# Running the second mixture's expert products inside the edge groups, with their outputs kept in DRAM

## The diff under test

The up and down products and the Gelus of one expert and one block are now a unit. There are 64 units. Three units (and the up products of a fourth) run ahead of the edge loop; in each of the first 60 groups (15 trips) TensorE does the down products of one unit and the up products of the next, ScalarE two Gelus, and VectorE adds the expert's bias to the unit's output and SyncE stores it in a DRAM buffer (256 KB a unit). The last down products follow the 15th trip, and the remaining trips have no units. The group's PSUM banks are rearranged to make room. Once the gates are known, VectorE weights the units' outputs, which are loaded back in 16 blocks of 1 MB through eight buffers, and the output is stored in four quarters.

```diff
+    NU = NBLK * E1
+    u_d = nc.dram_tensor("unit_out", (NU, P, BANK), F32, kind="Internal").ap()
...
+        HEAD = E1 - 1
+        MINTRIPS = T // GR
+        WITH = MINTRIPS - 1
+        assert GR == E1 and NU == GR * MINTRIPS
+        slots = [(featT[:, s * 4 * BANK:(s + 1) * 4 * BANK], f_in[4 + s], 16 * FT // FU) for s in range(4)] + \
+                [(at6[s], at_in[s], A6[s] + 16 * (NB * T // NS6)) for s in range(4)]
...
+            def store_unit(r, u):
+                sp.wait_ge(unit_kept, u + 1)
+                sp.dma_start(u_d[u], ubuf[r]).then_inc(unit_out[r], 16)
+
             for r in range(GR):
-                sp.dma_start(pt[:, r, :], groups[r]).then_inc(pt_in[r], 16)
-            with sp.Fori(0, trips) as i:
+                load_edges(r, r)
+            for u in range(HEAD):
+                store_unit(u % 2, u)
+            with sp.Fori(0, WITH) as i:
                 for r in range(GR):
                     sp.wait_ge(unpacked, i * GR + (r + 1))
-                    sp.dma_start(pt[:, r, :], groups[i * GR + (GR + r)]).then_inc(pt_in[r], 16)
-
-            sp.wait_ge(out_ready, 1)
-            sp.dma_start(out.rearrange("(t p) f -> p t f", p=P), resid[:, :, :]).then_inc(out_done, 16)
-            sp.wait_ge(out_done, 16)
+                    load_edges(r, i * GR + (GR + r))
+                    store_unit((r + HEAD) % 2, i * GR + (r + HEAD))
+            store_unit((NU - 1) % 2, NU - 1)
+            with sp.Fori(WITH, trips) as i:
+                for r in range(GR):
+                    sp.wait_ge(unpacked, i * GR + (r + 1))
+                    load_edges(r, i * GR + (GR + r))
+
+            for r in range(2):
+                sp.wait_ge(unit_out[r], 16 * (NU // 2))
+            for r in range(GR):
+                sp.wait_ge(pt_in[r], trips * 16 + (16 + PT0))
+                sp.sem_inc(sorting, 1)
+
+            def load_units(b):
+                to, loaded, _ = slots[b % 8]
+                sp.dma_start(to.rearrange("p (e w) -> p e w", e=E1), u_d[E1 * b:E1 * (b + 1)].rearrange("e p w -> p e w")).then_inc(loaded, 16)
+
+            for b in range(4):
+                load_units(b)
+            sp.wait_ge(weighed, 1)
+            for b in range(4, 8):
+                load_units(b)
+            outs = out.rearrange("(q t p) f -> q p t f", p=P, q=4)
+            for q in range(4):
+                sp.wait_ge(weighed, q + 2)
+                sp.dma_start(outs[q], resid[:, q * TB:(q + 1) * TB, :]).then_inc(out_done, 16)
+                if q < 2:
+                    for b in range(4 * (q + 2), 4 * (q + 3)):
+                        load_units(b)
+            sp.wait_ge(out_done, 64)
...
+            def keep_unit(r, e, u, stored):
+                dve.wait_ge(y_ready, u + 3)
+                if stored is not None:
+                    dve.wait_ge(unit_out[r], stored)
+                dve.sem_inc(sorting, 1)
+                dve.tensor_tensor(ubuf[r].rearrange("p (t f) -> p t f", t=SB4), ps[:, 7, :].rearrange("p (t f) -> p t f", t=SB4),
+                                  bc(b2rep[:, e, :], [P, SB4, P], 1), ALU.add).then_inc(unit_kept, 1)
+
+            for u in range(HEAD):
+                keep_unit(u % 2, u % E1, u, 16 * (u // 2) if u >= 2 else None)
...
+                take_sum(bk, i * GR + m, k + 5)
+                if units:
+                    u = m + HEAD
+                    keep_unit(u % 2, u % E1, i * GR + u, i * (8 * GR) + 16 * (u // 2))
+                dve.wait_ge(ez_ready, i * GR + (m + 1))
+                dve.tensor_tensor(vals[:, r, :, 0:HF].rearrange("p c (h e) -> p c h e", h=HEADS),
+                                  gt[:, m, :, 0:HF].rearrange("p c (h e) -> p c h e", h=HEADS),
+                                  vals[:, r, :, HF:TW].unsqueeze(3).to_broadcast([P, GRP, HEADS, EX]),
+                                  ALU.mult).then_inc(vals_ready, 1)
+
+            with dve.Fori(0, WITH) as i:
                 for m in range(GR):
-                    r = m % 2
-                    k = i * (5 * GR) + (5 * m + GR - 1)
-                    unpack((m + GR - 1) % GR, i * 16 + (16 * ((m + GR - 1) // GR + 1) + PT0), i * GR + (m + GR - 1))
-                    onehot((m + 1) % GR)
-                    bk = last_bucket(i * GR + m)
-                    dve.wait_ge(gathered[m], i * (16 * GRP) + (16 * GRP + GA0))
-                    dve.wait_ge(dst_ready, i * GR + (m + 1))
-                    pd = ps[:, 4 + r, 0:GRP * 8].rearrange("p (c k) -> p c k", k=8)
-                    dve.tensor_tensor(zt, gt[:, m, :, HF:TW], pd[:, :, 0:HEADS], ALU.add).then_inc(grp_c, 1)
-                    dve.wait_ge(grp_c, k + 2)
-                    dve.scalar_tensor_tensor(zt, zt, 0.2, zt, ALU.mult, ALU.max).then_inc(grp_c, 1)
-                    dve.wait_ge(grp_c, k + 3)
-                    dve.tensor_tensor(zt, zt, pd[:, :, HEADS:2 * HEADS], ALU.subtract).then_inc(grp_c, 1)
-                    dve.wait_ge(grp_c, k + 4)
-
-                    dve.tensor_scalar(zt, zt, 0.0, None, ALU.min).then_inc(z_ready, 1)
-                    take_sum(bk, i * GR + m, 1 - r, k + 5)
-                    dve.wait_ge(ez_ready, i * GR + (m + 1))
-                    dve.tensor_tensor(vals[:, r, :, 0:HF].rearrange("p c (h e) -> p c h e", h=HEADS),
-                                      gt[:, m, :, 0:HF].rearrange("p c (h e) -> p c h e", h=HEADS),
-                                      vals[:, r, :, HF:TW].unsqueeze(3).to_broadcast([P, GRP, HEADS, EX]),
-                                      ALU.mult).then_inc(vals_ready, 1)
-            take_sum(last_bucket(trips * GR), trips * GR, 1, trips * (5 * GR) + GR)
+                    group(i, m, True)
+            keep_unit((NU - 1) % 2, E1 - 1, NU - 1, 16 * ((NU - 1) // 2))
+            with dve.Fori(WITH, trips) as i:
+                for m in range(GR):
+                    group(i, m, False)
+            take_sum(last_bucket(trips * GR), trips * GR, trips * (5 * GR) + GR)
+            dve.sem_inc(weighed, 1)
...
-            dve.sem_inc(y_added, 2)
-            combine(E1, 0, 0)
-            dve.sem_inc(out_ready, 1)
+            for q in range(4):
+                for b in range(4 * q, 4 * q + 4):
+                    _, loaded, before = slots[b % 8]
+                    dve.wait_ge(loaded, before + 16 * (b // 8 + 1))
+                for e in range(E1):
+                    for b in range(4 * q, 4 * q + 4):
+                        for t in range(SB4):
+                            g = b * SB4 + t
+                            ins = dve.scalar_tensor_tensor(resid[:, g, :], slots[b % 8][0][:, e * BANK + t * P:e * BANK + (t + 1) * P],
+                                                           gates[:, g, e:e + 1], resid[:, g, :], ALU.mult, ALU.add)
+                    link(ins)
+                dve.sem_inc(weighed, 1)
...
+            def up1(u, b, e):
+                pe.wait_ge(hid_ready, u * C1 + 2)
+                for h in range(C1):
+                    pe.matmul(ps[:, 5 + h, :], w1bv[:, e, h * P:(h + 1) * P],
+                              featT[:, b * BANK:(b + 1) * BANK] if isinstance(b, int) else featT[:, bass.ds(b * BANK, BANK)],
+                              start=True, stop=True).then_inc(h_ready, 1)
+
+            def down1(u, r, e):
+                pe.wait_ge(hid_ready, u * C1 + (C1 + 2))
+                pe.wait_ge(unit_kept, u)
+                for t in range(SB4):
+                    for h in range(C1):
+                        ins = pe.matmul(ps[:, 7, t * P:(t + 1) * P], hid[r][:, h, t * P:(t + 1) * P], w2bv[:, e, h, :],
+                                        start=(h == 0), stop=(h == C1 - 1))
+                ins.then_inc(y_ready, 1)
+
+            pe.wait_ge(w1b_in, 48)
+            pe.sem_inc(hid_ready, 2)
+            up1(0, 0, 0)
+            for u in range(HEAD):
+                up1(u + 1, 0, u + 1)
+                down1(u, u % 2, u)
...
+            def group(i, m, units):
+                r = m % 2
+                bk = turned_edges((m + 1) % GR, i * GR + (m + 1), i * GR + (m + 2))
+                if units:
+                    down1(i * GR + (m + HEAD), (m + HEAD) % 2, (m + HEAD) % E1)
+                dst_side(1 - r, bk, i * GR + (m + 2))
+                if units:
+                    up1(i * GR + (m + HEAD + 1), i + 1, m)
+                pe.wait_ge(vals_ready, i * GR + (m + 1 + GR))
+                for q in range(GRP):
+                    ins = pe.matmul(ps[:, 4, 0:TW], oh[:, m, q, :], vals[:, r, q, :], start=(q == 0), stop=(q == GRP - 1))
+                ins.then_inc(sum_ready, 1)
+
+            pe.matmul(ps[:, 4, 0:TW], zeros_b[:, 0:P], zeros_b[:, 0:TW], start=True, stop=True).then_inc(sum_ready, 2)
+            dst_side(0, turned_edges(0, 0, 1), 1)
+            with pe.Fori(0, WITH) as i:
                 for m in range(GR):
-                    r = m % 2
-                    dst_side((m + 1) % GR, 1 - r, i * GR + (m + 1), i * GR + (m + 2))
-                    pe.wait_ge(vals_ready, i * GR + (m + 1 + GR))
```

(165 more changed lines are left out.)

1 line of the change is left out of this document (removed).

## What the kernel has to compute

```python
h = (x_flat @ W_gat).reshape(M, HEADS, NUM_EXPERTS)
e = leaky_relu(a_src[src] + a_dst[dst], negative_slope=0.2)
ee = jnp.exp(e - e_max[dst])
denom = jax.ops.segment_sum(ee, dst, num_segments=M)
msg = h[src] * (ee / (denom[dst] + 1e-16))[:, :, None]
agg = jax.ops.segment_sum(msg, dst, num_segments=M).reshape(M, HEADS * NUM_EXPERTS) + b_gat
scores = _layernorm(agg, ln_gamma, ln_beta).reshape(M, HEADS, NUM_EXPERTS).mean(1)
topk_s, topk_i = jax.lax.top_k(scores, TOP_K)
w = jax.nn.softmax(topk_s, axis=-1)
for ei in range(NUM_EXPERTS):
    g = jnp.where(topk_i == ei, w, 0.0).sum(-1)
    hh = gelu(x @ W1[ei] + b1[ei])
    out = out + g[..., None] * (hh @ W2[ei] + b2[ei])
```

## The kernel as it stood

| | value |
|---|---|
| busy share of the span | TensorE 85%, VectorE 57%, GpSimd 29%, ScalarE 23% |
| edge groups (start of the first gather to the last sum) | 3040 to 3462 us |
| gates (VectorE) | 3462 to 3495 us |
| expert products | 3495 to about 3750 us |
| store of the output | about 3755 to 3768 us |
| one load of ScalarE's table in the expert stage | 1283 ns |

### Profiler output for the unedited kernel

The page is one execution under the profiler, slowest core; times in us unless marked ns, Lnnn a source line. Parts: engine busy times, 40 slices in busy tenths (PEclk is TensorE's granted clock), DMA queues, the critical chain, the costliest instruction groups (busy, mean ns, idle before and its releaser), DMA issues.

```text
span 3768.3 us, 67738 instructions
## 1 busy us (share of the span) xinstructions
PE 3184.7 (85%) x24453; PEld 3037.0 (81%) x24454; DVE 2136.3 (57%) x3639; ACT 864.9 (23%) x1668; POOL 1111.3 (29%) x1038
## 2 busy tenths in 40 slices
PE   0387999999999998888559989989899868886898
PEld 0386999999999998887559989889899758786675
DVE  7988767632211111221359999999999533334432
ACT  4988211100000006555200000000000211111443
POOL 2000000067776774633300020020200057775000
PEclk9755999999999999989769999999999755555999
DMA  9899998998889977666338867767677221110001
GB/s 364 351 419 410 379 388 314 384 353 291 281 279 320 306 234 223 201 185 182 92 147 293 295 241 280 282 245 279 256 266 280 78 24 8 8 8 6 0 0 45
DMA packets 242206, 847.75 MB, mean 225 GB/s; under 512 B 57757, under 2 KB 123937, under 8 KB 154562
## 3 DMA queue, kind: packets, MB, share of 16 engines
q1 hardware_dynamic: 204866, 804.34, 59.6%
q0 software_dynamic: 31616, 23.40, 2.9%
q10 hardware_dynamic: 5632, 18.89, 1.3%
HBM read 807.22 MB, written 39.80 MB: 225 GB/s over the span
## 4 chain that ended last, share of the span: by engine, by line
PE 53%; issue 12%; DMA 11%; DVE 8%; POOL 7%; ACT 4%; SPq 2%; DVEq 1%; POOLq 0%; ACTq 0%; PEldq 0%
PE ps L1740 15%; PE ps L1539 14%; POOL work L696 7%; PE ps L1483 6%; DMA work<-in_adj 6%; DMA work<-in_adjT 3%; PE ps L1686 3%; PE ps L1701 3%; PE ps L1598 3%; PE ps L1586 3%; ACT work L1812 2%; DVE work L1223 2%; DMA work<-expert_weights 2%; PE ps L1757 1%; PE ps L1793 1%
## 5 line engine op out<-in xcount | busy, mean ns | idle before, releaser
L1740 PE MATMUL ps<-feat,work 128*128 x8192 | 939.5, 279 | 59.1 <-DVE work L1223 59.1
L1740 PEld LDWEIGHTS ps<-feat,work 128*128 128x128 f32 x8192 | 936.2, 196 | 62.9 <-issue 62.9
L1223 DVE SCALAR_TENSOR_TENSOR work<-work 128x2048 f32<-128x2048 f32 x256 | 594.3, 2336 | 17.9 <-DMA work<-in_adjT 14.1
L1539 PE MATMUL ps<-feat,work 128*128 (+1 forms) x5120 | 585.2, 278 | 10.2 <-DMA work<-in_adjT 10.1
L1539 PEld LDWEIGHTS ps<-feat,work 128*128 128x128 f32 x5120 | 583.5, 195 | 12.5 <-issue 11.2
L633 POOL DMA_INDIRECT sorted_edges<-gates x384 | 397.1, 1034 | 148.9 <-issue 129.9
L696 POOL DMA_INDIRECT work<-node_table,work x320 | 319.9, 1000 | 407.7 <-DVE work L1347 310.8
L1226 DVE TENSOR_SCALAR work<-work,fac 128x2048 f32<-128x2048 f32 x256 | 372.7, 1498 | 17.2 <-DMA work<-score_factors 16.6
L1812 ACT ACTIVATE work<-work 128x2048 f32<-128x2048 f32 x160 | 306.9, 1925 | 326.8 <-DMA work<-in_adj 326.8
L1483 PE MATMUL ps<-feat,work 128*128 x3072 | 347.9, 277 | 30.7 <-DMA work<-in_adjT 30.7
L1483 PEld LDWEIGHTS ps<-feat,work 128*128 128x128 f32 x3072 | 347.1, 194 | 31.8 <-issue 31.8
(11 more groups left out here) (362 smaller groups left out, 3530.7 us busy)
## 6 DMA issues: line engine op xcount, KB each, us to landing
work<-in_adjT SPq DMA_DIRECT2D x512, 1024.0 KB
work<-in_adj SPq DMA_DIRECT2D x160, 1024.0 KB, 10.1
work<-expert_weights SPq DMA_DIRECT2D x160, 322.0 KB, 3.5
expert_rows<-zeros_b SPq DMA_DIRECT2D x4, 2560.0 KB, 13.0
work<-expert_rows SPq DMA_DIRECT2D x40, 256.0 KB
expert_out<-work SPq DMA_DIRECT2D x40, 256.0 KB, 2.5
work<-score_factors ACTq DMA_DIRECT2D x8, 1024.0 KB, 9.6
sorted_edges<-gates POOLq DMA_INDIRECT x384
```

Source lines behind the costliest of these rows:

```text
L1223: dve.scalar_tensor_tensor(at6[r], at6[r], 0.0, prod[s], ALU.is_gt, ALU.mult).then_inc(e_ready, 1)
L1539: return pe.matmul(ps[:, kb + t // 4, (t % 4) * P:(t % 4 + 1) * P], at, featx[:, j, :], start=False, stop=False, skip_group_check=True)
L1740: ins = pe.matmul(ps[:, t // 3, (t % 3) * 129:(t % 3 + 1) * 129], at6[r][:, t * P:(t + 1) * P], feath[:, j, 0:129], start=False, stop=Fals ...
```

## Forecast, written ahead of the run

It took GpSimd's gathers to pace the edge groups and TensorE the expert stage, with merged groups bound by TensorE at clock 1.00. Terms -255 + 36 + 10 + 72 - 9 = -146 us gave 3,620 us, range 3,575 to 3,700 us.

## Timing with the edit

Faster: a run takes 4.4% less time than it did.

The changed kernel takes 3606.56 us (median of 4 runs, 3598.12 to 3609.89) and the kernel before 3767.48 us (median of 4): a ratio of 0.9564, 95% interval 0.955 to 0.9577. The profiled execution's span fell from 3768.3 to 3604.5 us, by 163.8 us.

A forecast was written before the change was run, and what follows sets the result against it.

The forecast's parts named there:

- The stage taken off the end: Behind the gates: the whole expert stage, from the gates to the last product, goes, about 255 us less.
- The clock in the merged groups: In the edge groups with units: the units' wide products may lift TensorE's granted clock from 0.50 to 1.00.
- The forecast's rival: Merged groups: clock stays at 0.50, 13.6 us a group, kernel about 4,010 us; slower by over 0.2% given 0.12.
- The price of a merged group: Edge groups: TensorE about 6.8 us, with waits 7.1 us against GpSimd's 6.5; 60 x 0.6 = 36 us more.
- Both terms: TensorE in a merged group at clock 1.00: 5.9 / 2 us for its own products plus 3.9 us for a unit.
- Two reloads that mostly hide: ScalarE in each merged group: two table reloads, mostly hidden, allowed for with engine waits in the 7.1 us.
- Weighting and readback: Behind the gates: VectorE weights 256 tiles at 0.28 us, 72 us; the 16.8 MB readback runs beside it.
- The store's rest: At the kernel's end: the last store falls from 13 us to a quarter of the output, about 9 us less.
- The start: Ahead of the edge loop: three units stand between VectorE and the loop's start, some 10 us more.
- The sum: Whole kernel: -255 + 36 + 10 + 72 - 9 = -146 us.

## Looking back

### Why the prediction was right

The main cause of the measured 160.9 us (3767.48 to 3606.56) is that the expert products moved from a stage of 251 us behind the gates into edge groups that were paced by GpSimd's gathers, where they cost 24.6 us; what stays behind the gates is the weighting, 70.1 us. With the same units, stores, readback and weighting but with the products in a loop ahead of the groups the kernel took 3800.77 us, slower than the kernel before (3771.40 us beside it).

- **The stage taken off the end.** Predicted 255 us, measured 251.4 us from the end of the gates to the end of the last product's use. The first up products had overlapped the gates by 5 us.
- **The clock in the merged groups.** The forecast rested on the clock rising from 0.50 to 1.00 there, and the trace shows 1.00 in every stretch from 3060 to 3450 us. At 1.00 the group's own small products fell from 2.3 to 1.2 us, so the clock paid back part of what a unit costs. The forecast's rival, a clock that stays at 0.50 with 13.6 us a group, was a real danger: with each of a unit's products cut to 32 columns TensorE was busy without a gap, was granted 0.50, and a group took 9.4 us; that kernel took 3756.09 us, against 3588.43 us with the products whole (both without Gelus, bias or stores in the groups). The rival's price, 13.6 us for whole products at 0.50, is not tested.
- **The price of a merged group.** Predicted 7.1 us, measured 6.83 us (four groups in 3427.15 - 3399.84 = 27.31 us), 6.5 us before. The size was near, but the reason was off: TensorE's work was put at 6.8 us, half of 5.9 us for the group's own products and 3.9 us for the unit, plus waits. With TensorE's products alone, and no Gelus, bias or stores, a group took GpSimd's 6.5 us at clock 1.00. Both terms were too large: with all units in a loop of their own TensorE did 570 products in 100 us, at 20 a unit 3.5 us a unit, and before the change it was busy 86.6 us of 100, 5.6 us of a group's 6.5. That makes 2.8 + 3.5 = 6.3 us, an estimate from these rows, so that 6.8 came so near 6.83 is luck. What sets the group is a ring of two engines: up products 1.83 us, the uncovered part of a table load 0.49 us, two Gelus 1.28 us, down products 2.05 us, destination products 1.02 us, and small gaps, 6.75 us together, and 0.3 us more between two trips of four groups. Two changes to this kernel show it. VectorE's one-hot, written whole, had stretched single gathers to 1.5 us, so GpSimd had little idle time either; with the one-hot written in five instructions the gathers were back at 1.0 us and the time stayed (3609.27 us); with plain copies in place of the Gelus as well, and so no table loads, it fell to 3590.47 us and the group to GpSimd's 6.5 us. "Two reloads that mostly hide" was right: there are two of 1.28 us in each group, and 0.49 us shows.
- **Weighting and readback.** Predicted 72 us, measured 70.1 us for 256 tiles, with 0.3 us between two quarters and no wait for a load: the readback hides behind the gates and the weighting. The store's rest fell by 11.1 us, predicted 9.
- **The start.** The three units ahead of the loop delay the first gather by 3.8 us, not 10; most of their work lies under the write of the node table (3013.6 to 3027.1 us in the chain), in which the loop had to wait anyway. What is left is the third unit's bias, which waits for the first unit's store (2.12 us) to free its buffer: VectorE goes on at 3033.38 us and not at 3029.43.

The sum, -146 us, missed the 164 us of the traces by 18: 11 us in the groups and 6 at the start; the misses of the other terms, up to 3.6 us each, cancel.

### What to carry to other kernels

Look for a stage paced by an engine that issues (here gathers at 1.3 us each), with TensorE at half the clock under it: wide products that need nothing from that stage may go there at little cost (here 24.6 us for a stage of 251 us), and the products already there may get cheaper. Read the granted clock of the merged stage first: with narrow products here it stayed at 0.50. Price the merged stage twice, once by each engine's sum and once by the ring of waits through the new instructions; here no engine's own work was over 6.5 us but for GpSimd's lengthened gathers, and the ring was 6.75 us. Shortening that ring gains only if the engine behind it is free too: plain copies in place of the Gelus alone gave nothing (3615.29 us), because the lengthened gathers then set the group at 6.94 us, and with the one-hot in five instructions as well they gave 16 us (3590.47 against 3606.56 us).

### What the runs showed of the hardware

In the changed kernel a gather of GpSimd that begins while VectorE writes the one-hot (two inputs in SBUF, 0.82 us) ends 0.87 us after that instruction, up to 1.54 us long, not 1.00 us; in five instructions of 128 columns, 0.29 us each, the same one-hot leaves the gathers at 1.00 us on average. The Trainium skill's page "SBUF — State Buffer", section "SBUF: two separate sides", says that VectorE and GpSimd have one port pair in common, held for a whole instruction, also by a VectorE operation with two SBUF inputs against a GpSimd operation that reads SBUF, and that the other one blocks. The long gathers agree. The other direction does not show: with only TensorE's products of a unit in the groups (no Gelus, bias or stores) a one-hot that began 0.25 us into a gather still took 0.82 us, and the gather 1.00 us.

```profile
3303.16 1.00 POOL L741 DMA_INDIRECT work<-node_table,work  x1 [0.31 <-issue]
...
3303.41 0.82 DVE L1390 TENSOR_TENSOR work<-iota,work 128x640 f32<-128x640 f32 x1
```

With plain copies in place of the Gelus no table load is left in the groups, though exponentials and copies still alternate. The Trainium skill's page "ScalarE: Activation LUTs", section "Table sets: the hidden batching unit", says that cheap functions such as copies stand in every set, and that the exponential and Gelu are the costly functions of different sets. The trace agrees: two loads a group with Gelus, none with copies. The section counts about 2.7 us for a load; the page's section "What ACT_TABLE_LOAD costs" gives 1283 ns of it to the load and about 1380 ns to a drain. The load took 1283 ns here, but the drain does not show: in the changed kernel a copy ended at 3345.76 us and the exponential behind the load began at 3347.08 us, 1.32 us later, and the measurement decides.

With the units' products cut to 32 columns TensorE was 100% busy by the profile, without a gap, at a granted clock of 0.50 from 3060 to 3600 us; with the products whole it was 99.6% busy at 1.00 (3200 to 3300 us). So read the granted clock beside the busy share.
